# Two row tiles for the edge products of a graph network's first layer

**Profiler page.** How to read it: one execution, slowest core, us unless ns; L and a number is a source line. 1 busy time by engine, 2 the same in 40 slices (tenths; PEclk the granted TensorE clock), 3 DMA queues, 4 the chain that set the end, 5 groups by cost and what they waited for, 6 DMA issues and landing times. The chain is left out here.

```text
span 7557.4 us, 129766 instructions
## 1 busy us (share of the span) xinstructions
PE 6509.4 (86%) x32834; PEld 5405.3 (72%) x32835; DVE 3826.6 (51%) x9052; ACT 4358.6 (58%) x8692; POOL 4539.1 (60%) x4799
## 2 busy tenths in 40 slices
PE   7888888888888888888888888888888888888888
PEld 5666666666666666666677777777777777777777
DVE  5443443444444344444446666666666665666655
ACT  5555555555555555555546666666666666666664
POOL 5666666666666666666644666666666666666665
PEclk9999999999999999999988999999999999999999
DMA  3222222222222222222211111111111111111111
GB/s 103 53 53 53 53 53 55 53 53 54 53 53 53 53 53 53 56 54 53 53 43 39 42 43 43 41 40 43 43 41 40 43 43 41 40 43 43 43 40 36
DMA packets 331465, 367.46 MB, mean 49 GB/s; under 512 B 87161, under 2 KB 256536, under 8 KB 331166
## 3 DMA queue, kind: packets, MB, share of 16 engines
q0 software_dynamic: 152000, 160.05, 11.9%
q1 hardware_dynamic: 46276, 130.67, 5.3%
q10 hardware_dynamic: 133146, 76.25, 3.6%
HBM read 358.17 MB, written 8.46 MB: 49 GB/s over the span
## 5 line engine op out<-in xcount | busy, mean ns | idle before, releaser
L964 PE MATMUL bank<-part_high,owner_hot 125*128 125x448 f32 (+1 forms) x10500 | 4223.2, 402 | 492.7 <-issue 431.1
L964 PE MATMUL bank<-part_low,owner_hot 125*128 125x448 f32 (+1 forms) x10500 | 4129.1, 393 | 435.9 <-issue 433.1
L943 POOL DMA_INDIRECT gathered<-projected_rows,indices x2500 | 2373.2, 949 | 1505.1 <-issue 628.1
L943 POOL DMA_INDIRECT gathered<-hidden_rows,indices x2250 | 2141.1, 952 | 1360.4 <-issue 622.1
L964 PEld LDWEIGHTS bank<-part_high,owner_hot 125*128 125x128 f32 x10500 | 2112.9, 201 | 820.0 <-issue 551.8
L964 PEld LDWEIGHTS bank<-part_low,owner_hot 125*128 125x128 f32 x10500 | 2121.5, 202 | 776.2 <-issue 567.7
L1065 ACT ACTIVATE owner_hot<-owner_in,minus_piece 125x256 fp32r<-125x256 f32 (+2 forms) x3948 | 1591.3, 484 | 75.7 <-remote 29.2
L1203 DVE SCALAR_TENSOR_TENSOR hidden<-window_f,places_now,bank 128x512 f32<-128x512 f32 x1500 | 1105.8, 737 | 815.3 <-remote 743.2
L1070 ACT ACTIVATE owner_hot<-owner_hot 125x1792 fp32r<-125x1792 f32 (+1 forms) x750 | 1275.5, 1701 | 23.8
L1262 DVE TENSOR_TENSOR sums<-sums,bank 97x48 f32 (+1 forms) x1250 | 246.7, 197 | 1977.4 <-remote 1296.8
L1086 ACT ACTIVATE message_parts<-messages 128x320 fp32r<-128x320 f32 x625 | 293.0, 469 | 1174.5 <-issue 696.4
(11 more groups left out here) (125 smaller groups left out, 2712.8 us busy)
## 6 DMA issues: line engine op xcount, KB each, us to landing
owner_in<-owner_rows SPq DMA_DIRECT2D x188, 448.0 KB
edges<-in_edge ACTq DMA_DIRECT2D x124, 400.0 KB
gathered<-projected_rows,indices POOLq DMA_INDIRECT x2500
gathered<-hidden_rows,indices POOLq DMA_INDIRECT x2250
hidden<-owner_rows SPq DMA_DIRECT2D x62, 448.0 KB
edges<-in_edge ACTq DMA_DIRECT2D x124, 200.0 KB
projected_rows<-projected SPq DMA_DIRECT2D x25, 168.0 KB
sources<-in_src_cols SPq DMA_DIRECT2D x1, 1562.5 KB, 6.4
```

Of the source, the lines that this page charges most:

```text
L943: pool.indirect_dma_start(gathered_rows(k, row)[:, t, :], None, table, bass.IndirectOffsetOnAxis(ap=index(k, odd(turn))[:, t:t + 1], axis= ...
L964: last = nc.tensor.matmul(bank[pick_home[home]][:, 0:PITCH * D].rearrange("p (f b) -> p f b", b=PITCH)[:, :, 0:rows.shape[2]], pick_hot(pi ...
```

**Timings so far.**

| | before |
|---|---|
| median of three runs | 7561.17 us |
| profiled execution | 7559.22 us |
| its span | 7557.4 us |
| TensorE matmuls busy | 6509.4 us (86%) |
| TensorE weight loads busy | 5405.3 us (72%) |
| VectorE busy | 3826.6 us (51%) |
| ScalarE busy | 4358.6 us (58%) |
| GpSimd busy | 4539.1 us (60%) |

**Computes.**

```python
# x: [12500, 32], src, dst: [400000], edge_attr_16: [400000, 16]
# w1a: [48, 96], b1a: [96]
h = jnp.maximum(_layernorm(x, axis=-1), 0.0)
...
h = jnp.concatenate([x[row], edge_attr], axis=1)
h = jnp.maximum(h @ w1a + b1a, 0.0)
h = h @ w1b + b1b
s = jax.ops.segment_sum(h, col, num_segments=x.shape[0])
cnt = jax.ops.segment_sum(jnp.ones((col.shape[0],), x.dtype), col, num_segments=x.shape[0])
agg = s / jnp.maximum(cnt, 1.0)[:, None]
h2 = jnp.concatenate([x, agg], axis=1)
h2 = jnp.maximum(h2 @ w2a + b2a, 0.0)
return h2 @ w2b + b2b
```

**Modification.** The edge product becomes three. Rows 0 to 31 of `edges` (tiles 0 and 1) and rows 32 to 63 (tiles 2 and 3) are each multiplied with their own 32 rows and 192 columns of `w_edge`, as two row tiles, into two banks of PSUM side by side; tile 4 is multiplied over all 128 rows with 96 columns, into the columns behind the first of the two. The banks alternate between 0, 1 and 1, 2 from chunk to chunk, so the first two products wait for VectorE's addition of the chunk before, and only the third waits for the copied picks. The bias leaves `w_edge` for all tiles but 4; it is added to the projected rows when they leave PSUM, by VectorE's copy, or by a product with a row of ones ahead of ScalarE's copy.

```diff
-        bank = [ctx.enter_context(nc.psum_tensor(f"bank{k}", [P, PSUM_COLS], F32)) for k in range(8)]
+        banks = ctx.enter_context(nc.psum_tensor("banks", [P, 8 * PSUM_COLS], F32))
+        bank = [banks[:, k * PSUM_COLS:(k + 1) * PSUM_COLS] for k in range(8)]
...
-                    act.dma_start(w_edge[EDGE_ROWS:EDGE_ROWS + 1, :, :], spread(b1a.unsqueeze(0), TILES, 1)
+                    act.dma_start(w_edge[EDGE_ROWS:EDGE_ROWS + 1, TILES - 1, :], b1a.unsqueeze(0)
...
+                        if by_scalar(g):
+                            nc.tensor.matmul(bank[2 + g % 2][0:NP, 0:GROUP * H1], one_row[:, :],
+                                             spread(bias_all[0:1, :], GROUP, 1), start=True, stop=False)
+                        pe.wait_ge(turned_copied, g + 1)
                         nc.tensor.matmul(bank[2 + g % 2][0:NP, 0:GROUP * H1], hidden_t[:, g % 2, 0:NP],
-                                         w_msg[:, :, :].rearrange("p j n -> p (j n)"), start=True,
+                                         w_msg[:, :, :].rearrange("p j n -> p (j n)"), start=not by_scalar(g),
...
+                    def add_bias(to, of):
+                        return nc.vector.tensor_tensor(to, of, spread(bias_all[0:NP, :], GROUP, 1), ALU.add)
...
-                                copy_projected(nc.vector.tensor_copy, dve, g, moved_by_vector)
+                                copy_projected(add_bias, dve, g, moved_by_vector)
...
-                edge_home = [k % 3 for k in range(SLOTS)]
...
+            FRONT = TILES // 2
+            FRONT_ROWS = FRONT * D_EDGE
+            FRONT_HOMES = ((0, 1), (1, 2))
+            LAST_HOMES = (0, 2)
+
+            def parity_of(k, turn):
+                return (odd(turn) + k) % 2
+
+            def front_product(k, turn, half):
+                return bank[FRONT_HOMES[parity_of(k, turn)][half]][:, 0:FRONT * H1]
+
+            def both_fronts(k, turn):
+
+                start = FRONT_HOMES[parity_of(k, turn)][0] * PSUM_COLS
+                return banks[:, start:start + 2 * PSUM_COLS].rearrange("p (s c) -> p s c", s=2)[:, :, 0:FRONT * H1]
+
+            def last_product(k, turn):
+                return bank[LAST_HOMES[parity_of(k, turn)]][:, FRONT * H1:(FRONT + 1) * H1]
...
                         pe.wait_ge(edge_in, 16 * i + 16)
+                        pe.wait_ge(rectified, SLOTS * i + (k + SLOTS - 1))
+                        pe.wait_ge(added, SLOTS * i + (k + SLOTS))
+                        for half in range(2):
+                            rows = slice(half * FRONT_ROWS, (half + 1) * FRONT_ROWS)
+                            nc.tensor.matmul(front_product(k, turn, half), edge_t(k, odd(turn))[rows, :],
+                                             w_edge[rows, half * FRONT:(half + 1) * FRONT, :].rearrange(
+                                                 "p t n -> p (t n)"), start=True, stop=True)
                         pe.wait_ge(picks_copied, picks_before(turn) + (picks_of(k, turn)[0] + ROUND + 1))
-                        pe.wait_ge(rectified, SLOTS * i + (k + SLOTS + 1 - since(edge_home, k)))
-                        nc.tensor.matmul(bank[edge_home[k]][:, 0:TILES * H1], edge_t(k, odd(turn)),
-                                         w_edge[:, :, :].rearrange("p t n -> p (t n)"),
+                        nc.tensor.matmul(last_product(k, turn), edge_t(k, odd(turn)), w_edge[:, TILES - 1, :],
                                          start=True, stop=True).then_inc(multiplied, 1)
...
-                                                 bank[edge_home[k]][:, (TILES - 1) * H1:TILES * H1], ACT.Relu)
+                                                 last_product(k, turn), ACT.Relu)
...
-                            tiles = tiles_in(k, odd(turn))
-                            other = bank[edge_home[k]][:, 0:tiles * H1].rearrange("p (t n) -> p t n", n=H1)
+                            other = both_fronts(k, turn)
+                            rows = gathered_rows(k, row)[:, 0:2 * FRONT, :].rearrange("p (s t) n -> p s (t n)", s=2)
...
-                                             w_edge[0:EDGE_ROWS + 1, :, :].rearrange("p t n -> p (t n)"),
+                                             w_edge[0:EDGE_ROWS, :, :].rearrange("p t n -> p (t n)"),
```

More of the change, by code:

```diff
@@ L120, in gnn_kernel @@
     assert NP * BLOCKS == N and ITERS * SLOTS == CHUNKS and LN_BLOCKS * LN_STEPS == BLOCKS
+    assert TILES // 2 * D_EDGE == 32 and TILES % 2
     assert GROUP * GROUPS == BLOCKS and BATCH * BATCHES == BLOCKS and LN_BLOCKS % BATCH == 0
@@ L409, in prepare @@
             projected = sb("projected", [P, ROW_SLOTS, GROUP, H1], scope=scope)
+            bias_all = sb("bias_all", [P, H1], scope=scope)
+            one_row = sb("one_row", [1, NP], scope=scope)
             hidden_t = sb("hidden_t", [P, 2, P], scope=scope)
@@ L440, in prepare @@
             N_EDGE_WEIGHTS = TILES + 2
+            bias_in = sem("bias_in")
+            ones_ready = sem("ones_ready")
             LEAD = 2
@@ L512, in copy_self @@
                                        ).then_inc(self_copied, 1)
+                    act.dma_start(bias_all[:, :], b1a.partition_broadcast(P)).then_inc(bias_in, 16)
                     act.wait_ge(diagonals_clear, 4)
@@ L603, in _ @@
                             pe.wait_ge(diagonals_in, 16 * N_DIAGONALS)
-                        pe.wait_ge(turned_copied, g + 1)
+                            pe.wait_ge(bias_in, 16)
+                            pe.wait_ge(ones_ready, 1)
                         if g >= 2:
@@ L678, in _ @@
                     nc.vector.memset(ln_eps[:, :], LN_EPS).then_inc(ln_eps_ready, 1)
+                    nc.vector.memset(one_row[:, :], 1.0).then_inc(ones_ready, 1)
                     nc.vector.memset(zero_col[:, :], 0.0)
@@ L686, in _ @@
                         centre(dve, step, norm)
+                    dve.wait_ge(bias_in, 16)
                     for step in range(LEAD):
@@ L830, in window_home @@
             def window_home(k, turn):
-                return window_banks[(odd(turn) + k) % 2]
+                return window_banks[parity_of(k, turn)]
             placed_home = [n % 2 for n in range(ROUND)]
@@ L1236, in add_edges @@
                             dve.wait_ge(picked, picks_before(turn) + (picks_of(k, turn)[-1] + ROUND + 1))
-                            tiles = TILES
                             other = edge_r(k, odd(turn))
-                        rows = gathered_rows(k, row)[:, 0:tiles, :]
+                            rows = gathered_rows(k, row)
                         nc.vector.tensor_tensor(rows, rows, other, ALU.add).then_inc(added, 1)
@@ L1399, in _ @@
                             pe.wait_ge(edge_in, 16)
-                            nc.tensor.matmul(bank[0][:, 0:TILES * H1], edge_t(0, 0)[0:EDGE_ROWS + 1, :],
-                                             w_edge[0:EDGE_ROWS + 1, :, :].rearrange("p t n -> p (t n)"),
+                            nc.tensor.matmul(bank[0][:, 0:TILES * H1], edge_t(0, 0)[0:EDGE_ROWS, :],
+                                             w_edge[0:EDGE_ROWS, :, :].rearrange("p t n -> p (t n)"),
                                              start=True, stop=True).then_inc(multiplied, 1)
```

**Outcome.** Change in run time: +1.7%.

The changed kernel takes 7688.63 us (median of eight runs, 7674.69 to 7690.14) against 7559.73 us (eight runs, 7551.93 to 7566.01): a ratio of 1.0167, with a 95% interval of 1.0156 to 1.0178. That is 129 us slower; about 30 us was forecast.

A forecast was written before the change was run, and what follows sets the result against it. TensorE was taken to bound layer 0. Products saving 30 to 95 us, a new wait costing 125 to 155 us, both partly absorbed, and a few us for the bias gave about 30 us more: 7590 us, range 7450 to 7730.

The forecast's parts named there:

- the new products would save: Layer 0's edge product, split into row tiles and tile 4: 0.05 to 0.15 us less per chunk, 30 to 95 us over 625.
- the wait for VectorE's addition: Ahead of layer 0's front products, after stalls when the previous chunk's addition is late: 0.2 to 0.25 us per chunk, 125 to 155 us.
- absorbed: In layer 0, part of both the saving and the new wait disappears because stalls follow gathers and instructions; no size given.
- The case for the other side: Layer 0: row tiles overlap wholly, 0.3 us per chunk, wait falls into stall time; about 7430 us; chance of faster 0.37.
- the row tiles overlap wholly: In layer 0's edge product, 384 columns would cost as much as 192, saving 0.33 us per chunk; the prediction doubted it.
- The late additions: After stalls in layer 0, VectorE's addition starts late; three timeline cases would make the products wait 0.47, 0.38 and 0.94 us.
- TensorE for the bound: In layer 0 TensorE bounds the kernel, working 53.1 of 61.7 us at a granted clock of 0.92.
- A few us once: The bias matmuls of the projection add a few us, a single time.
- The four more matmuls a chunk: In layer 0, the extra matmuls per chunk were expected to feed the stalls; no size given.
- the stalls follow the gathers: In layer 0, TensorE's stalls of one to three microseconds were said to follow gathers and instructions.

**Why the prediction was wrong in size and right in direction.**

It forecast a slower kernel by 30 us, and 129 us were measured, a ratio of 1.0167.

**The main cause is that the one product became three, which hold TensorE longer than the one they replace.** It was predicted that the new products would save 0.05 to 0.15 us a chunk, an amount of the author's that no run shows. This is the step that failed, by its sign: in its place the runs show a loss. From the last piece to the transpose TensorE's sequence went from 1.01 to 1.12 us, which is 69 us over the 625 chunks of layer 0 if all of it counts. Cutting the product in three over the whole array, with nothing else changed, made the kernel 43 us slower (7484.09 against 7441.08 us, a ratio of 1.0053, interval 1.0037 to 1.0070). On a chip of the same speed (7438.23 us before) the whole change cost 61 us (1.0081). Of the 43 us the longer sequence, 0.04 us a chunk, gives 25 us; the rest goes with a lower clock. This shows the cause of the larger part of 61 us. The other half of the 129 us was not found on these chips, and its cause stays open.

**The direction came out by luck.** The forecast had its sign from the wait for VectorE's addition, 125 to 155 us against 30 to 95 us that the products were to save. Alone the wait cost 11 us, and the saving was a loss. The sum was loose too: its terms give 30 to 125 us more, and no amount stood for the part "absorbed" that brought this to 30 us. The case for the other side, 0.3 us saved in each chunk and a free wait, was put at 7430 us, but comes to 188 us less, about 7373 us.

**The overlap was not the weak point.** The prediction doubted that the row tiles overlap wholly. The overlap was complete: two row tiles took 0.52 us to the next product, and one of them alone took the same 0.52 us. In the whole array the two took 0.65 us.

**The changes of tiling cost more than the overlap gave.** The prediction had no measured amount for them. Measured, the way in takes 0.30 us in place of 0.21, the pair gives over to tile 4 0.20 us later than the 0.33 us that one such product takes in the whole array, and tile 4 behind it takes 0.30 us in place of 0.20: together 0.39 us, more than the overlap's 0.33 us. The cut into three alone adds 0.04 us, which was not counted; with 0.39 and less 0.33 us that makes, but for rounding, the 0.11 us measured. The weight loads differ with it: over the whole array the first product's load started 0.2 us ahead of it, under the last piece; with row tiles it started only with the product. With the tile-4 product put between the two row tiles, which doubles the changes, the sequence grew to 1.73 us. In the kernel's time, however, the row tiling is the smaller part: with the same three products over the whole array it took 1.0060 of the time before, with row tiles 1.0081, with intervals that overlap.

**The wait was real and nearly free.** The wait for VectorE's addition was put at 0.2 to 0.25 us a chunk, 125 to 155 us, with a part of it absorbed. With the wait alone added to the kernel before, it took 7452.17 us against 7441.08 us, 11 us more (1.0015). TensorE waited there for VectorE 103.8 us in 2 ms, 0.32 us a chunk, more than was forecast. But in return the stalls inside the pieces shrank, to 109.5 us from 144.2 us in the kernel with only the bias moved, so that all idle time was 0.83 us a chunk against 0.76; and busy time fell by the same 0.07 us, at a granted clock of 0.96 instead of 0.93. The late additions from which the estimate was read were there, but said nothing of what the wait would displace. On the chip of the result the wait was not added alone. In the changed kernel the stalls ahead of the new products are 117.5 us of 2 ms there and 22.5 us on the other chip, so it can have cost more there; no run shows it.

**TensorE's time counts only in part, when much is added.** The prediction took TensorE for the bound, so that each microsecond of its work would count. With the tile-4 product between the row tiles TensorE's sequence was 0.61 us a chunk longer than in the changed kernel, 381 us in all, and the kernel 92 us slower. Idle time fell from 0.70 to 0.35 us a chunk, and busy time grew by 0.47 us only, as the granted clock rose from 0.91 to 0.93. For the 0.11 us of the change the share that counts is not known: on the chips of the experiments the chunk grew by 0.08 us, against the kernel with only the bias moved.

**The granted clock had no term in the sum.** On the chip of the result it fell from 0.93 to 0.89 in layer 0. TensorE's busy time grew there by 0.21 us a chunk, twice the 0.11 us of the sequence, while its idle time stayed (0.86 and 0.84 us). So some 50 of the 119 us that layer 0 lost are left for more time at the lower clock, if the 69 us of the sequence count in full; this is a remainder and was not measured by itself. With the product cut in three the clock was 0.91 against 0.93 with only the bias moved; over whole executions it was 0.919 to 0.921 in four runs, against 0.929 to 0.937 in nineteen of the kernel before. Why three products bring the clock down is not settled. After the cut the stalls lie ahead of the window sums rather than the pieces (326.9 and 3.4 us of 3.6 ms, against 28.6 and 260.6 us with only the bias moved), but no run moved them alone. It also stays open why the same change cost 1.0167 on one chip and 1.0081 on another.

**The bias was sized rightly.** "A few us once" were 8 us in the trace (the first edge product at 98.0 us against 90.2). On the other chip it was 94.9 against 90.3 us, and the kernel took 7448.00 against 7441.08 us with only the bias moved, 1.0009, with an interval that reaches just below 1.

**The four more matmuls a chunk did not feed the stalls.** It was expected that they would. Idle time was 0.75 us a chunk with the product cut in three and 0.76 us with only the bias moved. That the stalls follow the gathers is seen: between 1000 and 1300 us of the kernel before, each of the 27 stalls of TensorE over 0.6 us begins within 1.4 us of the end of a row of gathers, mostly of eight, and the rows end about 12.3 us apart. That they follow the number of instructions was not shown: most often 51 to 57 matmuls lie between two such stalls there and 61 to 64 with the product cut in three, at rows of gathers that still end about 12.3 us apart.

**What to carry to other kernels.**

Row tiles inside a stream of whole-array matmuls pay for the way in and the way out in every round: here 0.39 us against 0.33 us won by overlap. From these two numbers the author's estimate is that they need to stay in one tiling for more columns than one f32 product of 192, or the neighbours must be tiled as well; no run here tried either. And where an engine is neither idle for long nor always busy, a cost or a saving of it should be weighed by runs and not by its length: of 381 us added to TensorE's sequence 92 us came through, while 25 us added by the cut in three came with 43 us.

**What was not expected of the hardware.**

- A wait added ahead of TensorE can go with a higher granted clock: 0.96 in layer 0 with the wait alone, against 0.93 with only the bias moved, and 0.936 to 0.941 over the whole execution in its ten runs, against 0.929 to 0.937 in nineteen of the kernel before. TensorE's busy time per chunk was 5.25 us against 5.32.
- Behind a change of tiling the weight load was not taken ahead of its product: it started with it, where over the whole array it started 0.2 us before.
- An f32 product cut from one of 480 columns into three of 192, 192 and 96 costs 0.04 us more for the same columns, and 43 us in the kernel.
- The same kernel before takes 7560 us in one place and 7438 to 7441 us on two chips, and the ratio of the change differs between them (1.0167 and 1.0081) by more than their intervals. A difference of one per cent between kernels on different chips therefore says little.
